# A sixteen-graph network on one core: three lanes, attention weights turned in blocks of 32x32

## The diff under test

The stages are dealt to three lanes anew: a runs G0 and F0, e runs G1, F1, G2 and F3 (F3 of the graph before), and l runs F2 and G3. On VectorE a fourth lane, t, holds the new transposes. Scratch, layernorm statistics and semaphores belong to a lane and no longer to a graph's parity; x has four buffers. In G3 VectorE transposes each 128x512 tile of weights in place, in blocks of 32x32, and TensorE multiplies each block with its 32 rows of values in a 32x32 tile of the array. As a block of key columns lands on the partitions of its query block, the values are also kept in three copies that are shifted by 32, 64 and 96 partitions, which DMA makes in each layer. Some copies out of PSUM go from VectorE to ScalarE (G0, F1, the keys of G3); the masks of G1 are made in its own stage. All order strings are new. A turn of the outer loop in the middle has 83 filler letters before and 192 after; over all turns they are 2275 and 4163 letters, of two instructions each. `W`, `M` and `cut` name constants and scratch.

```diff
-X_BUFFERS = 3
+X_BUFFERS = 4
+BLOCKS = P // 32
-SCRATCH = 9216
+SCRATCH = (3328, 9116, 9216 + 2048)
...
-        EP, AP, LP = banks[0:2], banks[2], banks[3:8]
+        AP, EP, LP = banks[0:2], banks[2:4], banks[4:8]
...
+        LANE = (A, A, E, E, E, L, L, E)
...
+        def weights_of(g, h):
+            if h == AH - 1:
+                return cut(L, PX, T * N)
+            return cut(L, G3_P + h * T * N, T * N)
+        def probabilities(g, n):
+            return weights_of(g, n % AH)[:, tile(n // AH, N)]
+        def shifted_values(g, shift):
+            if shift == 1:
+                return [(XN[L][:, :, 0:D], slice(0, T))]
+            if shift == 2:
+                return [(cut(L, G3_H + N, N).rearrange("p (t d) -> p t d", t=T), slice(0, T))]
+            return [(cut(L, G3_VR, (T - 1) * D).rearrange("p (t d) -> p t d", t=T - 1), slice(0, T - 1)),
+                    (cut(L, G3_Q, D).rearrange("p (t d) -> p t d", t=1), slice(T - 1, T))]
+        def values_at(g, shift, t):
+            if shift == 0:
+                return cut(L, G3_V + t * D, D)
+            if shift == 1:
+                return XN[L][:, t, 0:D]
+            if shift == 2:
+                return cut(L, G3_H + N + t * D, D)
+            return cut(L, G3_VR + t * D if t < T - 1 else G3_Q, D)
...
-        def lane_of(stages):
-            for g in range(graphs):
+        def lane_of(stages, behind):
+            for g in range(graphs + 1):
                 for stage in stages:
-                    yield from stage(g)
-        def lanes_run(turns, stages, prepare=None, keep_quarter=None):
-            run = {lane: lane_of(stages[n]) for n, lane in enumerate("ael")}
+                    at = g - (stage in behind)
+                    if 0 <= at < graphs:
+                        yield from stage(at)
+        def lanes_run(turns, stages, behind=(), prepare=None, keep_quarter=None):
+            run = {lane: lane_of(stages[n], behind) for n, lane in enumerate("aelt"[:len(stages)])}
             run["p"] = prepare() if prepare else iter(())
             for lane in run:
                 next(run[lane], None)
-            for h in range(graphs + 1):
-                for turn in turns[min(h, 2) if h < graphs - 1 else h - graphs + 4]:
+            for h in range(graphs + 2):
+                for turn in turns[min(h, 3) if h < graphs - 1 else h - graphs + 5]:
                     if turn in QUARTERS:
                         keep_quarter(QUARTERS.index(turn))
                     else:
                         next(run[turn], None)
-            for which in "pael":
...
+                def copies(g):
...
+                    for layer in range(2):
+                        yield
+                        sp.wait_ge(*done("att_psum", g, layer * T))
+                        for shift in range(1, BLOCKS):
+                            at = AD * shift
+                            for to, tiles in shifted_values(g, shift):
+                                whole = cut(L, G3_V, N).rearrange("p (t d) -> p t d", t=T)[:, tiles, :]
+                                sp.dma_start(to[0:P - at], whole[at:P]).then_inc(s["vr_ready"], 16)
+                                sp.dma_start(to[P - at:P], whole[0:at]).then_inc(s["vr_ready"], 16)
...
-                def g3_turn(g, layer, n):
-                    k = layer * T * AH + n
-                    yield
-                    pe.wait_ge(*done("att_p", g, k))
-                    if g == graphs - 1:
-                        if n == 2 * AH + 1:
-                            pe.wait_ge(*done("h3_part", g, 2 * layer))
-                        if n >= len(TURN_BANKS):
-                            pe.wait_ge(*turned(layer, n - len(TURN_BANKS), g))
-                    elif n == 2 * AH:
-                        pe.wait_ge(*done("h3_part", g, 2 * layer))
-                    elif n == 2 * AH + 3:
-                        pe.wait_ge(*done("att_max", g, layer * T * AH + 3 * AH))
-                    elif n >= 1:
-                        pe.wait_ge(*turned(layer, n - 2 if n > 2 * AH + 2 else n - 1, g))
-                    for j in range(T):
-                        last = pe.transpose(turn_bank(g, n)[:, tile(j)], probabilities(g, layer, n)[:, tile(j)], ident)
-                    last.then_inc(s["pT_psum"], 1)
-                def g3_values(g, layer, pair):
-                    yield
-                    pe.wait_ge(*turned(layer, AH * (2 * pair + 2) - 2, g))
-                    pe.wait_ge(*turned(layer, AH * (2 * pair + 2) - 1, g))
-                    for j in range(T):
-                        if j:
-                            yield
-                        for h in range(AH):
-                            last = mm(LP[4][h * AD:(h + 1) * AD, 0:2 * P], cut(g, G3_V + j * D, D)[:, tile(h, AD)],
-                                      weights_T(g, h)[:, tile(j, 2 * P)], start=j == 0, stop=j == T - 1, tile_position=(0, h * AD))
+                def g3_values(g, layer):
+                    yield
+                    pe.wait_ge(*done("att_turned", g, (layer + 1) * T * AH - 1))
+                    pe.wait_ge(*done("vr_ready", g, 128 * (layer + 1) - 1))
+                    for t in range(T):
+                        if t:
+                            yield
+                        for shift in range(BLOCKS):
+                            values = values_at(g, shift, t)
+                            for i in range(BLOCKS):
+                                rows, j = slice(i * AD, (i + 1) * AD), t * BLOCKS + (i + shift) % BLOCKS
+                                for h in range(AH):
+                                    moving = weights_of(g, h).rearrange("p (q n) -> p q n", q=T)[rows, :, tile(j, AD)]
+                                    last = mm(LP[i][h * AD:(h + 1) * AD, 0:P], values[rows, tile(h, AD)], moving,
+                                              start=t == 0 and shift == 0, stop=t == T - 1 and shift == BLOCKS - 1,
+                                              tile_position=(i * AD, h * AD))
                     last.then_inc(s["pv_psum"], 1)
...
                 def g3(g):
...
-                        yield from g3_scores(g, layer, 0)
-                        yield from g3_scores(g, layer, 1)
-                        for n in range(T * AH):
-                            yield from g3_turn(g, layer, n)
-                            if n % AH == AH // 2 and n // AH + 2 < T:
-                                yield from g3_scores(g, layer, n // AH + 2)
-                            if n % (2 * AH) == 2 * AH - 1:
-                                yield from g3_values(g, layer, n // (2 * AH))
+                        for q in range(T):
+                            yield from g3_scores(g, layer, q)
+                        yield from g3_values(g, layer)
...
-                lanes_run(PE_TURNS, ((g0,), (f0, g1, f1, g2), (f2, g3, f3)), prepare, keep_quarter)
+                lanes_run(PE_TURNS, ((g0, f0), (g1, f1, g2, f3), (f2, g3)), (f3,), prepare, keep_quarter)
...
+                def g3_gather(g, layer):
+                    out = cut(L, G3_H + layer * N, N).rearrange("p (q i n) -> p q i n", q=T, i=BLOCKS)
+                    for i in range(BLOCKS):
+                        if i % 2 == 0:
+                            yield
+                        if i == 0:
+                            act.wait_ge(*done("pv_psum", g, layer))
+                        last = f(out[:, :, i, :], lp(i, P).rearrange("p (q n) -> p q n", q=T), ACT.Copy)
+                    last.then_inc(s["h3_part"], 1)
...
-                def g3_turned(g, layer, n):
-                    k = layer * T * AH + n
-                    yield
-                    v.wait_ge(*done("pT_psum", g, k))
-                    if n == 2 * AH:
-                        v.wait_ge(*done("pv_psum", g, 2 * layer))
-                    pt = weights_T(g, n % AH).rearrange("p (j n) -> p j n", j=T)
-                    v.tensor_copy(pt[:, :, tile(n // AH % 2)], turn_bank(g, n)[:, :].rearrange("p (j n) -> p j n", j=T)).then_inc(s["pT_dve"], 1)
+                def g3_turned(g):
+                    for k in range(2 * T * AH):
+                        yield
+                        v.wait_ge(*done("att_p", g, k))
+                        p = probabilities(g, k % (T * AH))
+                        v.transpose(p, p).then_inc(s["att_turned"], 1)
...
-                lanes_run(DVE_TURNS, ((g0,), (f0, g1, f1, g2), (f2, g3, f3)), prepare)
+                lanes_run(DVE_TURNS, ((g0, f0), (g1, f1, g2, f3), (f2, g3), (g3_turned,)), (f3,), prepare)
...
-    nc = bacc.Bacc("TRN2", target_bir_lowering=False, num_devices=1)
+    nc = bacc.Bacc("TRN2", target_bir_lowering=False, num_devices=1, dynamic_dma_scratch_size=2048)
```

More of the change, by code:

```diff
@@ L79 @@
 SP_TURNS = (
[L80 to L84, removed]
+    ("la"),
+    ("ella"),
+    ("elllae"),
+    ("elllae"),
+    ("elllae"),
+    ("elle"),
+    ("le"),
 )
 PE_TURNS = (
[L87 to L96, removed]
@@ L142 @@
-    ("lllllllelllllllllllllllllllllllllllllllllllllll"),
+    ("aa"),
```

(136 more changed lines are left out.)

633 lines of the change are left out of this document (314 added, 319 removed).

## The computation

```python
for layer in range(4):       # x: (16, 512, 128), adj: (16, 512, 512)
    x = x + gnn[layer](layernorm(x), adj)
    x = x + ffn[layer](layernorm(x))
# G0: gated graph network (3 steps, GRU)   F0: mixture of 8 experts
# G1: graph attention, one head            F1: attention over 64 learnt slices, 8 heads
# G2: mean of the neighbours               F2: state space block (Mamba 2, chunks of 128)
# G3: masked attention, two layers         F3: MLP on the top half of the rows
def graph_mha(x, mask, Wq, Wk, Wv):              # each layer of G3, 4 heads of 32
    scores = einsum('bqhd,bkhd->bhqk', q, k) / 32 ** 0.5
    attn = softmax(where(mask, scores, -1e9))    # 512 x 512 for each head
    return einsum('bhqk,bkhd->bqhd', attn, v)
```

## The kernel as it stood

| | |
|---|---|
| time, median of 3 | 3141.73 us (3141.57 to 3142.94) |
| profiled execution | 3142.11 us, span 3140.3 us |
| TensorE busy | 3033.1 us (97%), 23268 matmul instructions |
| VectorE busy | 2203.2 us (70%) |
| ScalarE busy | 1669.9 us (53%) |
| GpSimd busy | 668.6 us (21%) |
| granted TensorE clock | 0.996 |

### One profiled run, no edit

One profiled execution on the slowest core, in us unless ns is written; L12 is line 12 of the kernel. 1 busy time (PEld: TensorE's weight loads), 2 busy tenths in 40 slices (PEclk: granted clock), 3 DMA queues, 4 the chain that ended last, 5 costly groups with the idle time before them and its releaser, 6 DMA issues.

```text
span 3140.3 us, 59956 instructions
## 1 busy us (share of the span) xinstructions
PE 3033.1 (97%) x23268; PEld 2138.3 (68%) x23268; DVE 2203.2 (70%) x7047; ACT 1669.9 (53%) x3346; POOL 668.6 (21%) x788
## 2 busy tenths in 40 slices
PE   7999999999999999999999999999999999999998
PEld 4776676766667576666767667676766757667786
DVE  3466777767777776777777677776777777676654
ACT  1436556554655655466465645655465565546544
POOL 0011313123131311313132131312213131221312
PEclk8999999999999999999999999999999999999999
DMA  3000000000000000000000000000000000000000
GB/s 127 18 8 15 1 25 1 25 1 5 21 1 25 1 25 1 5 21 1 24 1 8 18 1 24 1 25 1 5 21 1 25 1 8 1 5 5 2 8 5
DMA packets 28762, 40.50 MB, mean 13 GB/s; under 512 B 1344, under 2 KB 17728, under 8 KB 28224
## 3 DMA queue, kind: packets, MB, share of 16 engines
q1 hardware_dynamic: 28480, 36.67, 3.6%
HBM read 28.28 MB, written 4.19 MB: 10 GB/s over the span
## 4 chain that ended last, share of the span: by engine, by line
PE 80%; DVE 7%; ACT 7%; issue 3%; POOL 1%; DMA 1%; SPq 0%; DVEq 0%; ACTq 0%
PE ps L457 61%; PE ps L1090 7%; PE ps L935 6%; ACT scratch L1098 6%; DVE scratch L1924 2%; PE ps L464 2%; PE ps L635 1%; PE ps L821 1%; DVE scratch L1420 1%; POOL scratch L2155 1%; PE ps L601 1%; DVE scratch L1941 1%; DVE xn L1423 1%; ACT L1098 1%; DVE scratch L1426 1%
## 5 line engine op out<-in xcount | busy, mean ns | idle before, releaser
L1098 ACT ACTIVATE scratch<-scratch 128x512 f32<-128x512 f32 (+4 forms) x832 | 566.6, 692 | 119.8 <-DVE scratch L1924 94.7
L457 PE MATMUL ps<-scratch 128*128 128x128 f32 (+6 forms) x4608 | 527.6, 378 | 27.8 <-DVE scratch L1420 8.8
L457 PEld LDWEIGHTS ps<-weights_sb,scratch 128*128 128x128 f32 (+3 forms) x3840 | 451.8, 182 | 121.9 <-issue 103.9
L2155 POOL TENSOR_SCALAR scratch<-scratch 128x512 f32<-128x512 f32 x512 | 368.0, 736 | 736.7 <-DVE scratch L1931 736.1
L457 PE MATMUL ps<-weights_sb,scratch 128*128 128x128 f32 (+3 forms) x3840 | 489.3, 276 | 0.8 <-DVE scratch L1578 0.5
L1098 ACT ACTIVATE scratch<-ps,weights_sb 128x512 f32<-128x512 f32 x368 | 253.4, 689 | 403.4 <-PE ps L457 403.2
L457 PE MATMUL ps<-xT,weights_sb 128*128 128x512 f32 x864 | 440.2, 605 | 10.6 <-ACT scratch L1098 10.6
L457 PEld LDWEIGHTS ps<-scratch 128*128 128x128 f32 (+5 forms) x4608 | 333.9, 159 | 170.7 <-issue 78.6
L1924 DVE CUSTOM_DVE_ANT_0 scratch<-ps,nomask 128x512 f32<-128x512 f32 x512 | 335.4, 683 | 24.0 <-PE ps L457 24.0
L935 PEld LDWEIGHTS ps<-weights_sb,scratch 128*128 128x128 f32 x2048 | 226.8, 140 | 162.8 <-issue 89.0
L935 PE MATMUL ps<-weights_sb,scratch 128*128 128x128 f32 x2048 | 307.2, 278 | 12.6 <-ACT adjf L1098 5.8
(11 more groups left out here) (174 smaller groups left out, 4656.9 us busy)
## 6 DMA issues: line engine op xcount, KB each, us to landing
adj<-adj SPq DMA_DIRECT2D x16, 1024.0 KB, 5.4
weights_sb<-weights SPq DMA_DIRECT2D x1, 4605.0 KB, 21.8
x_in<-x SPq DMA_DIRECT2D x16, 256.0 KB, 5.7
scratch<-scratch SPq DMA_DIRECT2D x32, 128.0 KB, 2.3
out<-x SPq DMA_DIRECT2D x16, 256.0 KB, 2.3
scratch<-raw SPq DMA_DIRECT2D x1, 1645.0 KB, 11.5
weights_sb<-weights SPq DMA_DIRECT2D x1, 499.0 KB, 5.5
scratch<-raw SPq DMA_DIRECT2D x1, 384.0 KB, 3.8
```

Source lines behind the costliest of these rows:

```text
L457: return pe.matmul(o, lhsT, rhs, start=start, stop=stop, **k)
L1098: return act.activation(o, a, func, **k)
L2155: pool.tensor_scalar(p, p, cut(g, G3_RI + n, 1), 1.0, ALU.mult, ALU.mult).then_inc(s["att_p"], 1)
```

## On the chip

The kernel now needs 7.2% more time.

The changed kernel takes 3366.27 us (3362.83 to 3369.50, 4 runs) against 3141.65 us before: a ratio of 1.0716, 95% interval 1.07 to 1.0732. It is slower by 225 us (median of 4 runs on either side).

A forecast was written before the change was run, and what follows sets the result against it. TensorE, busy 3033 of 3140 us, was taken as the bound: 3033 - 278 - 307 - 115 (old products) + 508 + 150 = 2991 us, plus 107 idle about 3098; predicted 3090 us, range 2970 to 3240.

The forecast's parts named there:

- The cost of one product: TensorE's 32x32 value products: row and column tiles both overlap, 9 ns for each of 16384 instructions, 150 us added.
- The way to the other side: Value products: row tiles don't overlap when four column tiles precede each; 27 ns each, 440 us, kernel about 3390 us; slower 0.33.
- The fillers as a term of the sum: TensorE's fillers: 4550 (278 us) replaced by 8326 at 61 ns each, about 508 us.
- The transposes of TensorE: 2048 attention-weight transposes leave TensorE, 307 us; VectorE gains 512 block transposes, some 300 us, which it has room for.
- The balanced lanes: Stage lanes: with a fourth x buffer they should save a few waits; no size given.
- The deeper pipeline: Outer loop: two more turns, already in the filler count.

## Looking back

### Why the prediction was wrong

**What sets the outcome.** The forecast was 3090 us, faster than before; the kernel takes 3366 us against 3142 us before. The main cause is the supply of TensorE's instructions in the 32x32 products. Each of the 32 attention layers (two for each graph) issues 256 of them, recorded as 512 matmuls with a weight load each, so 1024 instructions, all or three quarters of them in a row. The profile shows instructions arriving in packets of 256, at one packet per 3.45 to 4.03 us where TensorE waits for them. That is 27 to 31.5 ns for a pair of load and matmul, while the tiles take a pair each 12.5 ns in a spurt. TensorE stops without waiting for any semaphore, and from one stop to the next in a layer there are 128 matmuls in all 48 cases of the trace. With fillers put between the products it is still 128, fillers counted; so the count of instructions makes the stop, and not tiles or banks. With 128 recorded matmuls in a layer, on all 128 rows, and all else kept, the kernel took 3058 us (it does not compute the reference's sums): the form of the products costs 308 us, more than the whole loss of 225. Between the two kernels the packets differ by 96 (309 against 213).

The supply is the largest part of these 308 us, not all of them. The products take 386 us of the changed kernel and 118 us of the one on all rows; the other 40 us are in the fillers, at the lower clock. With half of the products left out, one layer ran the 256 matmuls that were left without a stop, 14 ns each; at that pace, an estimate, all 16384 would take 229 us. So about 157 us go with the stops and the lower clock inside the products, and 111 us are what four times as many small matmuls take even when nothing stops them. Without stops and with the full clock the kernel would take about 3366 - 157 - 40 = 3169 us by this estimate, still more than the 3142 before.

**The cost of one product: the step that failed.** The prediction read from the kernel before that four column tiles (7 ns between starts) overlap and four row tiles too, and took 9 ns for each of 16384 recorded matmuls, 150 us. The overlap is real: 128 started within 1.6 us, 12.5 ns each. But the rate of a short burst was carried over to a burst of 512, and what feeds it was not priced. They cost 23.5 ns each, 386 us in all instead of 150: the first 129 to 256 of a layer come at 12.5 to 14 ns, the rest at 27 to 31.5. Of the 236 us that the term was short, about 157 are the stops and the lower clock, and about 79 the difference between 9 and 14 ns. The Trainium skill, TensorE: Matmul & The Clock Gate, section Measured speedup vs the span model, puts 4x4 packing at 10.6 times the speed of one tile at N=512; the 12.5 ns of a spurt against the 150 ns of a lone 128-column transpose is 12 times, in that direction. Over whole layers it is 23.5 ns and so 6 times, and no run here sustains more.

**The way to the other side.** The prediction gave 3390 us, near the measured time, for the case that row tiles do not overlap when four column tiles precede each, at 27 ns for a matmul. The measured price of 23.5 ns is near that, but the mechanism is another, and the nearness is luck: in a spurt the matmuls start 12.5 ns apart, and with half of the products left out one layer ran all 256 that were left in 3.58 us, 14 ns each. A price that a missing overlap sets would hold for each of them.

**The clock.** The forecast took the clock of before for all instructions and had no term for a change of it. In the two layers looked at closely it fell to half (0.50), after the second stop in one and after the first in the other, and stayed so through the rest of the products and most of the work just behind them (42 fillers took 3.80 us where they take 2.52 at full clock); the mean went from 0.996 to 0.964. The 8326 fillers were busy 564 us, not the forecast 508; with the products on all rows they were busy 523 us at a clock of 0.997. With the same work, but the fillers moved from behind the products to between them, the kernel took 3310.5 us at 0.986: 56 us less. That is not the clock alone: between the two profiled executions, idle time is 22 us less and busy time 22 us less.

**The fillers as a term of the sum.** They were entered at 508 us against 278. With the 150 us for the products replaced by the 122 us that they are busy in the version on all rows, the forecast's sum is 2991 - 150 + 122 + 107 = 3070 us, and that version took 3058. Part of this agreement is luck: TensorE was busy 3010 us there and not 2963, and idle 47 us and not 107. Read as the cost of fillers that could be had back, the term is wrong: leaving all fillers out made the changed kernel slower, 3421 us at a clock of 0.898, and the one before too, 3200 us at 0.962. They stand in waits for ScalarE and VectorE, and without them the clock is lower.

**What held.** The transposes of TensorE were taken out and VectorE had room for its own: 512 of 694 ns (341 us busy, estimated 300), its busy share 67%, and the largest wait of TensorE for it adds up to 8 us. ScalarE did as much as before (1680 us busy against 1670). The balanced lanes did save waits, as forecast: with the products on all rows TensorE is idle 47 us against 107 us before. The deeper pipeline adds one turn of the outer loop (17 to 18), where the prediction spoke of two; no term of its sum rests on that. The DMA of the shifted values has no part in the 308 us: it was kept in the version of 3058 us. That version is 83 us faster than the kernel before, which suggests that the rest of the change is worth having; no kernel here computes the reference's sums with products that are as cheap to issue. Why a turn of the outer loop then still takes 179 us was not taken apart.

**What stays open.** Idle time behind "issue" is 107 of the about 157 us put down to stops and clock; how much of the rest is the lower clock was not told apart by a run, and the 14 ns behind this split come from one layer's products. What in the supply takes 3.45 us or more is not shown: in the layer looked at, a packet begins 1.05 to 1.12 us after TensorE restarts, takes about 0.9 us, and the next spurt begins 1.44 to 1.57 us after its end. Whether small tiles by themselves lower the clock was not tried alone; with half of the products it stayed at 0.99 or more.

### What to carry to other kernels

Price a burst of small matmuls twice and take the larger: by what overlapping tiles take (here 12.5 to 14 ns each) and by the supply of their instructions, here 27 ns or more for a load and a matmul once a burst is longer than what was fetched ahead (129 to 256 matmuls). Cutting a product into 32x32 tiles keeps the array's work and multiplies the instructions. Keep such bursts short, or put long matmuls between them so that the supply catches up; fillers moved there won back 56 of the 308 us. The count of packets on the instruction queue and idle time behind "issue" are where it shows; and before fillers are called cost, look at what clock and which waits are left without them.

### What the runs showed of the hardware

- Instructions come in packets of 256 of 64 bytes (309 packets, 5.06 MB; 96 packets more for 24576 instructions more), one per 3.45 to 4.03 us when TensorE runs out of them. At the start of a layer's products 129 to 256 pairs of load and matmul were at hand.
- 32x32 matmuls of 128 float32 columns on different tiles start 12.5 ns apart in a spurt. The Trainium skill, TensorE: Matmul & The Clock Gate, section Wait — 56ns, not 53.3ns?, says of back-to-back matmuls that start-to-start "never drops below ≈25 ns however small N is"; for products on different tiles the trace has 128 starts in 1.6 us, and the measurement decides.
- The granted clock went to 0.50, which is 1.2 of 2.4 GHz, in layers whose products run with stops, and in the layer shown above it came back to 1.00 only during the 42 full-size fillers behind them (1532.5 to 1533.5 us).
- VectorE transposes 128x512 float32 in place, in blocks of 32x32, in 694 ns, as long as its copy of that size out of PSUM before (684 ns).
